# Two wide sums in place of four half-width ones in a Winograd middle step, with intermediates moved from PSUM to SBUF

### Which function is being tuned?

```python
# x: (16, 128, 64, 64) float32
def layer0(x):                       # g_pos, g_neg: (3, 128, 128, 3, 3)
    v = dac(x * input_factor)        # clip, round to 8 bits
    patches = unfold2d(pad(v), 3, 3)
    fv = patches + 0.1 * patches ** 3
    outs = [einsum('bctfyx,ocyx->btfo', fv, (g_pos - g_neg)[i]) for i in range(3)]
    mem = adc(outs[2])               # adc: round to steps of 2**-8, clip
    for i, bit in enumerate(reversed(range(3))):
        mem = mem + adc(outs[i]) * 2.0 ** bit
    return mem * output_factor + bias

def layer1(x):
    q, k, v = Wq @ x, Wk @ x, Wv @ x
    ek = exp(k)
    return Wm @ (q * ((exp(B) @ (ek * v)) / (exp(B) @ ek)))

x = x + layer0(group_norm(x))
x = x + layer1(group_norm(x))
```

### What does the change do?

In `mix_middle` the four sums and differences of 512 columns become one sum and one difference of 1,024 columns over both banks of A, both written to `duo`, which grows from 3 to 4 halves. The four operations behind them then read both inputs from `duo`; before, each read one input from A. The two operations that write A come ahead of the last one that writes `u`, and the waits on the end of the step go by `inner_made`, as that is now signalled last. In `ratio` the first product is written to `ekv` in SBUF and not to PSUM, so the second operation reads SBUF alone. The slot tables move: the ratio from slot 4 to 5 of its cycle, the low half of z from 7 to 6, the bias from slot 16 to 17, and the spread of the second normalisation's statistics from 14 to 13.

```diff
--- before.py
+++ after.py
@@ -48,8 +48,8 @@
 
 L2_PE = (1, 3, 6, 7)
 L2_ACT = (1, 3, 5, 8)
-L2_DVE = (2, 4, 6)
-L2_POOL = (7, 8)
+L2_DVE = (2, 5, 6)
+L2_POOL = (6, 8)
 X_STATS = (1, 3, 4, 6)
 X_SPREAD = 7
 X_GROUP = 9
@@ -57,9 +57,9 @@
 COMBINE = (21, 0)
 DOUBLE = (13, 33)
 RESIDUAL = (25, 7)
-BIAS = (16, 32)
+BIAS = (17, 32)
 X1_STATS = (28, 30, 9, 13)
-X1_SPREAD = 14
+X1_SPREAD = 13
 X1_GROUP = 15
 LOW = (28, 33, 7, 11)
 X1_MOMENTS = 15
@@ -124,8 +124,8 @@
 
         m2 = sb("m2", [P, 2, HALF])
 
-        duo = sb("duo", [P, 3, HALF])
-        duo_flat = duo[:, :, :].rearrange("p a n -> p (a n)")
+        duo = sb("duo", [P, 2, 2, HALF])
+        duo_flat = duo[:, :, :, :].rearrange("p a b n -> p (a b n)")
         delta = duo_flat[:, 0:PX].rearrange("p (t k c) -> p t k c", k=4, c=W)
         ab = duo_flat[:, PX:PX + HALF].rearrange("p (t e c) -> p t e c", e=2, c=W)
 
@@ -967,7 +967,7 @@
                     dve.wait_ge(tl_ready, nth(image, NG, g - 1))
                 if mixed:
 
-                    dve.wait_ge(mid_mixed, nth(mixed[0], STEPS, mixed[1]))
+                    dve.wait_ge(inner_made, nth(mixed[0], STEPS, mixed[1]))
                 at = g * ROWS
                 flat = duo_flat[:, 0:PX].rearrange("p (k w) -> p k w", w=W)
                 nc.vector.tensor_tensor(flat, f[:, at + 2:at + 2 + ROWS, :], f[:, at:at + ROWS, :], ALU.subtract
@@ -996,18 +996,18 @@
                 h, i = divmod(n, NP)
                 bank = A[n % 2]
                 rows = u[i].rearrange("p (t k c) -> p t k c", k=4, c=W)
-                minus, plus = duo[:, 0, :], duo[:, 1, :]
-
-                def tiles(t):
-                    return t.rearrange("p (t w) -> p t w", w=W)
+                plus, minus = duo[:, 0], duo[:, 1]
+
+                def tiles(t, k):
+                    return t[:, k, :].rearrange("p (t w) -> p t w", w=W)
 
                 dve.wait_ge(m2_copied, nth(p, STEPS, n))
                 dve.wait_ge(mid_ready, nth(p, STEPS, n))
 
                 if n:
-                    dve.wait_ge(mid_mixed, nth(p, STEPS, n - 1))
+                    dve.wait_ge(inner_made, nth(p, STEPS, n - 1))
                 elif prev:
-                    dve.wait_ge(mid_mixed, nth(p - 1, STEPS, STEPS - 1))
+                    dve.wait_ge(inner_made, nth(p - 1, STEPS, STEPS - 1))
                 for g, slot in enumerate(TRANSFORM):
                     if n * 6 - 2 < slot <= n * 6 + 4 and (nxt or g > 1):
                         dve.wait_ge(t_ready, nth(p if g > 1 else p + 1, NG, g))
@@ -1017,22 +1017,18 @@
                     dve.wait_ge(summed, nth(p, HALVES, h - 1))
                 if i == 1 and (prev or h):
                     dve.wait_ge(first_done, nth(p, HALVES, h - 1))
-
-                near, far = bank[:, 0, :], bank[:, 1, :]
-                nc.vector.tensor_tensor(minus, near, m2[:, 0, :], ALU.subtract)
-                nc.vector.tensor_tensor(plus, far, m2[:, 1, :], ALU.add).then_inc(plus_made, 1)
+                nc.vector.tensor_tensor(plus, bank[:, :, :], m2[:, :, :], ALU.add).then_inc(plus_made, 1)
+                nc.vector.tensor_tensor(minus, bank[:, :, :], m2[:, :, :], ALU.subtract).then_inc(minus_made, 1)
                 dve.wait_ge(plus_made, nth(p, STEPS, n))
-                nc.vector.tensor_tensor(near, near, m2[:, 0, :], ALU.add)
-                nc.vector.tensor_tensor(far, far, m2[:, 1, :], ALU.subtract).then_inc(minus_made, 1)
+                nc.vector.scalar_tensor_tensor(out=rows[:, :, 2], in0=tiles(plus, 1), scalar=4.0, in1=tiles(plus, 0),
+                                               op0=ALU.mult, op1=ALU.add)
                 dve.wait_ge(minus_made, nth(p, STEPS, n))
-                nc.vector.scalar_tensor_tensor(out=rows[:, :, 2], in0=tiles(plus), scalar=4.0, in1=tiles(near),
-                                               op0=ALU.mult, op1=ALU.add)
-                nc.vector.scalar_tensor_tensor(out=rows[:, :, 1], in0=tiles(far), scalar=2.0, in1=tiles(minus),
+                nc.vector.tensor_tensor(bank[:, 0, :], plus[:, 0, :], plus[:, 1, :], ALU.add)
+                nc.vector.scalar_tensor_tensor(out=bank[:, 1, :], in0=minus[:, 1, :], scalar=8.0,
+                                               in1=minus[:, 0, :], op0=ALU.mult, op1=ALU.add
+                                               ).then_inc(mid_mixed, 1)
+                nc.vector.scalar_tensor_tensor(out=rows[:, :, 1], in0=tiles(minus, 1), scalar=2.0, in1=tiles(minus, 0),
                                                op0=ALU.mult, op1=ALU.add).then_inc(inner_made, 1)
-                dve.wait_ge(inner_made, nth(p, STEPS, n))
-                nc.vector.tensor_tensor(near, near, plus, ALU.add)
-                nc.vector.scalar_tensor_tensor(out=far, in0=far, scalar=8.0, in1=minus, op0=ALU.mult, op1=ALU.add
-                                               ).then_inc(mid_mixed, 1)
 
             def combine_planes(p, h):
 
@@ -1068,9 +1064,9 @@
 
 
                 dve.wait_ge(guess_ready, nth(image, NG, k))
-                nc.vector.tensor_tensor(sums[w][0], sums[w][0], by_half(rec[w]), ALU.mult).then_inc(rec_ready, 1)
+                nc.vector.tensor_tensor(by_half(ekv[w]), sums[w][0], by_half(rec[w]), ALU.mult).then_inc(rec_ready, 1)
                 dve.wait_ge(rec_ready, nth(image, NG, k))
-                nc.vector.scalar_tensor_tensor(out=by_half(rec[w]), in0=sums[w][0], scalar=2.0, in1=by_half(rec[w]),
+                nc.vector.scalar_tensor_tensor(out=rec[w], in0=ekv[w], scalar=2.0, in1=rec[w],
                                                op0=ALU.subtract, op1=ALU.mult).then_inc(refined, 1)
                 dve.wait_ge(refined, nth(image, NG, k))
                 nc.vector.tensor_tensor(by_half(rec[w]), sums[w][1], by_half(rec[w]), ALU.mult).then_inc(ratio_ready, 1)
```

### Where does the old version spend its time?

The page is one execution under the profiler, slowest core; times in us unless marked ns, Lnnn a source line. Parts: engine busy times, 40 slices in busy tenths (PEclk is TensorE's granted clock), DMA queues, the critical chain, the costliest instruction groups (busy, mean ns, idle before and its releaser), DMA issues.

```text
span 1596.9 us, 22842 instructions
## 1 busy us (share of the span) xinstructions
PE 1467.8 (92%) x7792; PEld 619.8 (39%) x7792; DVE 1404.3 (88%) x2165; ACT 1097.2 (69%) x1451; POOL 644.9 (40%) x625
## 2 busy tenths in 40 slices
PE   1499999999999999999999999999999999999864
PEld 1244444344443434434343433434343443434321
DVE  4869899998989899998989998898999989898646
ACT  5456767776867777677776776777677768675344
POOL 2221335352544444353444534354453525544412
PEclk9699999999999999999999999999999999999987
DMA  5010111313222231323113132311313232112231
GB/s 199 1 53 14 40 27 37 102 48 106 54 64 70 54 105 28 106 53 100 46 42 104 29 105 56 104 42 41 105 29 104 54 106 54 45 36 53 54 79 53
DMA packets 29179, 103.85 MB, mean 65 GB/s; under 512 B 4032, under 2 KB 4224, under 8 KB 29056
## 3 DMA queue, kind: packets, MB, share of 16 engines
q1 hardware_dynamic: 20416, 70.86, 12.0%
q0 software_dynamic: 8640, 31.46, 10.4%
HBM read 37.29 MB, written 33.55 MB: 44 GB/s over the span
## 4 chain that ended last, share of the span: by engine, by line
PE 55%; DVE 27%; issue 9%; POOL 4%; ACT 4%; DMA 0%; DVEq 0%; POOLq 0%; SPq 0%; ACTq 0%
PE A L474 10%; PE A L476 9%; PE A L475 9%; PE B L474 5%; PE L L534 5%; PE B L475 5%; PE B L476 5%; PE L L565 3%; PE L L578 2%; DVE duo L973 2%; POOL zl L1277 2%; DVE duo L976 2%; DVE A L1025 1%; DVE uall L1028 1%; DVE t L985 1%
## 5 line engine op out<-in xcount | busy, mean ns | idle before, releaser
L1285 POOL TENSOR_TENSOR T<-t,T 128x512 f16<-128x512 f32 x192 | 248.4, 1320 | 563.9 <-ACT T L687 563.9
L474 PE MATMUL A<-T,WH 128*128 128x504 f16 (+1 forms) x1152 | 439.2, 381 | 1.0 <-ACT uall L729 1.0
L476 PE MATMUL A<-T,WL 128*128 128x504 f16 (+1 forms) x1152 | 437.6, 380 | 0.0
L475 PE MATMUL A<-T,WH 128*128 128x504 f16 (+1 forms) x1152 | 437.6, 380 | 0.0
L705 ACT ACTIVATE junk<-xr,shift 128x1024 f16<-128x1024 f32 x256 | 293.8, 1148 | 11.7 <-DVE xr L1058 4.5
L474 PE MATMUL B<-T,WH 128*128 128x504 f16 (+1 forms) x576 | 223.4, 388 | 30.9 <-POOL T L1285 20.5
L475 PE MATMUL B<-T,WH 128*128 128x504 f16 (+1 forms) x576 | 222.4, 386 | 0.0
L476 PE MATMUL B<-T,WL 128*128 128x504 f16 (+1 forms) x576 | 222.0, 385 | 0.0
L1277 POOL TENSOR_TENSOR zl<-shared,zh 128x512 f16<-128x512 f32 x120 | 157.1, 1310 | 131.2 <-ACT zh L749 120.8
L474 PEld LDWEIGHTS A<-T,WH 128*128 128x128 f16 x1152 | 115.2, 100 | 195.2 <-issue 82.7
L749 ACT ACTIVATE zh<-xr,bi,rs 128x1024 f16<-128x1024 f32 x61 | 75.5, 1238 | 152.0 <-PE L L534 148.0
(11 more groups left out here) (151 smaller groups left out, 2470.8 us busy)
## 6 DMA issues: line engine op xcount, KB each, us to landing
xr<-in_x_dram SPq DMA_DIRECT2D x64, 512.0 KB, 5.8
out_dram<-xr SPq DMA_DIRECT2D x64, 512.0 KB, 2.7
xr<-shared POOLq DMA_DIRECT2D x60, 512.0 KB, 4.6
xr<-in_L_conv_g_pos_dram SPq DMA_DIRECT2D x3, 576.0 KB, 10.5
xr<-in_L_conv_g_neg_dram SPq DMA_DIRECT2D x3, 576.0 KB, 11.2
xr<-in_L_conv_Wm_dram SPq DMA_DIRECT2D x2, 32.0 KB, 10.3
xr<-in_L_conv_Wq_dram SPq DMA_DIRECT2D x1, 32.0 KB, 11.4
xr<-in_L_conv_Wk_dram SPq DMA_DIRECT2D x1, 32.0 KB, 11.0
```

The source lines that it names most:

```text
L474: nc.tensor.matmul(to, wh, th, start=fresh and y == 1, stop=False, skip_group_check=True)
L475: nc.tensor.matmul(to, wh, tl, start=False, stop=False, skip_group_check=True)
L476: done = nc.tensor.matmul(to, wl, th, start=False, stop=y == 2, skip_group_check=True)
L1285: last = nc.gpsimd.tensor_tensor(low, t32[:, pair, :, :, :].rearrange("p t e w -> p (t e w)"), high, ALU.subtract)
```

### How fast was the old version?

| what | before |
|---|---|
| time, median of 3 (lowest to highest) | 1597.11 us (1596.16 to 1598.65) |
| profiled execution: its time; its span | 1598.65 us; 1596.9 us |
| mean granted TensorE clock | 0.978 |
| TensorE busy | 1467.8 us (92%) |
| VectorE busy | 1404.3 us (88%) |
| ScalarE busy | 1097.2 us (69%) |
| GpSimd busy | 644.9 us (40%) |
| chain that ended last, by engine | TensorE 55%, VectorE 27%, issue 9%, GpSimd 4%, ScalarE 4% |

### Faster or slower?

New time over old: 1.0292, so slower.

The change made the kernel slower: 1644.3 us, median of 4 (1643.44 to 1645.58), beside 1597.88 us for the kernel before on the same chip. The ratio is 1.0292, with a 95% interval of 1.0274 to 1.031. That lies outside the forecast range.

A forecast was written before the change was run, and what follows sets the result against it. TensorE was taken to bound the stage. From 1597 us, contention reaching TensorE added 12 us and the slots gave 5 us back: 1597 + 7 = 1604 us, range 1586 to 1626.

The forecast's parts named there:

- What bounds the stage: Stage the change touches: TensorE bounds it, busy 196.2 of 200 us at full clock; VectorE's 88% is not the limit by itself.
- What the change removes: Middle step: two of eight VectorE instructions go, 2 x 0.3 us less overlap per step, about 40 us of VectorE over 96 steps.
- Contention: VectorE operations with two SBUF inputs against GpSimd: about 6 us per image overlap, split evenly, 3 us on each engine.
- How much reaches TensorE: Through the low half of z: a quarter of GpSimd's 3 us, 0.75 us per image, 12 us in all.
- The slots: Low half of z one slot earlier gives part back, ratio one slot later takes some; balance 5 us back.
- the way in which the kernel could become faster: Earlier low half removes TensorE's waits on it, shorter chain absorbs the contention: 1587 us; faster was given 0.31.

### Why the prediction had the direction right and the size wrong

The kernel was forecast to be 7 us slower and was 46 us slower.

**The main cause.** The change moved four VectorE operations per step from one PSUM and one SBUF input to two SBUF inputs, and those and GpSimd's instructions delay one another. With the new middle step alone the kernel took 1675.0 us beside 1596.5, 5.0% more. With GpSimd's low halves made for 32 of 512 columns only, in both, the new step took 1555.8 us beside 1561.5, 0.4% less. And with the old step's eight operations in their old order, but two or four of them given a second SBUF input, it took 1656.6 and 1682.0 us. The whole change, at 1644.3 us, is that loss of 78 us less 32 us that its other parts, the slot tables and the ratio, give back. The cost reached TensorE in two ways: it waited longer for the low half of z, which GpSimd makes, and its clock fell after the longest of these waits.

**What bounds the stage: half right.** The prediction said that TensorE, busy 196.2 of 200 us at full clock, was the bound and VectorE at 88% not. That told how little could be gained, and rightly so: with GpSimd out of the way the new step saved 35 us of VectorE and 5.7 us of time. It did not tell how much could be lost. A full engine stays full only while its inputs come in time, and in the kernel after, TensorE fell to 190.6 of 200 us while VectorE rose from 186.8 to 190.7.

**What the change removes: near, but by a wrong sum.** Two operations of 1,024 columns were put at 1.22 us each and took 1.218 and 1.212. The saving was put at 2 x 0.3 us less overlap per step, 40 us of VectorE in all. Four operations of 0.69 us less two of 1.22 are only 0.32 us per step, 31 us over 96 steps. With GpSimd's work cut the saving was 35 us, so that 40 came close is in part luck.

**Contention: the mechanism was right, the size was halved.** The prediction took the overlap as chance: the four operations run for 14 us per image, and GpSimd was busy 43% of the time. It split the resulting 6 us evenly: 3 us per image, 48 us in all, on each engine. Measured on the kernel after: the four operations averaged 905 ns and not 690 as before, which is 83 us over 384 of them, and GpSimd's busy time rose by 94 us. Two things were left out. First, GpSimd's work is not spread evenly against VectorE's; with the new step alone its scaling of z went from a mean of 1,127 to 1,898 ns, of which 770 is its undisturbed length, while its subtraction for the rows' low half stayed at 1,320. Second, older operations with two SBUF inputs suffer too: the cubic term's (1,024 columns) went from 1,224 to 1,626 ns, though the change does not touch it.

**How much reaches TensorE: the step that failed most.** It was assumed that a quarter of GpSimd's delay reaches TensorE, 12 us in all, with nothing measured behind the quarter, and TensorE's clock was put at no cost. With the new step alone GpSimd's busy time rose by 114 us and the kernel took 78 us longer. TensorE's idle time grew by 57 us, half of GpSimd's delay, and the same matmuls kept it busy 19 us longer (1487.2 and 1467.8 us). The trace says by which way: in 1,200 us TensorE's wait for the low half of z rose from 14.1 to 62.8 us, and its busy time fell by as much (48.7 and 49.7 us). One wait of about 3.36 us per image had come, where the longest was 1.4 before, and after nine of the 13 such waits in the 1,200 us the granted clock fell to half for some microseconds. The waits before the change were the warning. The low half of z was already the last input to arrive, 26 times in that stretch at the weight loads, so there was no slack left to absorb more.

**The slots: wrongly weighed.** The prediction put the earlier low half and the later ratio at 5 us back in all, and named them as the way in which the kernel could become faster. Alone, the new tables cost 15 us (1611.5 us): the wait for the low half vanished, and a wait of 22.7 us for the ratio came. Together with the new step and ratio they gave 32 us back: TensorE's waits stayed under 1.7 us in the steady part, its clock stayed full there, and its busy time fell by 18 us to 1469.4. A slot table is worth something only beside the lateness that it answers. Of the 32 us the part of the ratio's own edit was not run apart; its second operation grew only from 692 to 741 ns on average, 3 us in all.

**The kernel after as a whole.** It shows less of the wait for z (19.2 us in the 1,200) and more of the others: 15.0 us for the ratio, 10.3 for the weighted values, 7.7 for the rows' low half. VectorE and GpSimd were both late, and the slot tables only chose which of their results TensorE waits for. How the loss divides between VectorE's own lengthening and GpSimd's stays open for this kernel: cutting GpSimd's work removes both together. For the new step without the new tables the traces put it on GpSimd, as VectorE there was busy less in the 1,200 us than before (1103.1 and 1114.7 us), and TensorE's longer wait for GpSimd's low half makes up nearly all of its added idle time there.

### What carries over to other kernels?

Before an intermediate is moved from PSUM to SBUF, look at what GpSimd does at that moment: in the kernel before, all 768 operations of the middle step had a PSUM input and took 675 to 700 ns, whatever GpSimd did; with two SBUF inputs one stretched to 1.65 us and held GpSimd up too. Fewer and wider instructions can lose to more and narrower ones that keep one input in PSUM. Price such a change at the consumer: if GpSimd's result is already the last input that TensorE waits for, expect much of the new delay to arrive (half of it did here, as idle time), and look whether the longer wait lowers TensorE's clock, which cost a third as much again; and retune the queue positions only together with the change that makes something late, since the same tables lost 15 us alone and belong to a part that gained 32 us here.

### What did the runs show of the hardware?

Two SBUF operands in place of two PSUM operands, with no other edit, cost 60 us or 3.8%; four cost 85 us or 5.4%. The loss is not in proportion to the number: the first two took most of it. TensorE's idle time grew by 51 us with two and by 59 us with four; its busy time, for the same matmuls, by 7.5 and by 24.5 us, so that most of what the second two added is its lower granted clock (0.975 on average with two, 0.966 with four, 0.978 before). Of GpSimd's instructions the scaling of 512 columns by itself suffered most, from a median of 773 ns in the kernel before to 2,052 ns with only the new step, while the subtraction that makes the rows' low half kept a mean of 1,320 ns in both the kernel before and the one with the new step alone. It is not always the same engine that loses. In the kernel before, one scaling took 2.89 us from 861.95 on while VectorE's two operations beside it kept their 1.22 us; at the place shown in the kernel after, both sides stretched, to 1.65 and 1.58 us. What decides it was not measured.

VectorE's two operations, then the medians of the scaling (minimum, median, maximum in ns), the kernel before first, then the new step alone:

```profile
862.01 1.22 DVE L950 SCALAR_TENSOR_TENSOR f<-f,q 128x1024 f32<-128x1024 f32 x1
863.14 1.22 DVE L973 TENSOR_TENSOR duo<-f 128x1024 f32<-128x1024 f32 x1
...
L1272 POOL TENSOR_SCALAR shared<-xr,rs,bi x124: 762/773/2889, 189.4 to 1575.7; 128x512 f32<-128x512 f32 x124
```

```profile
L1268 POOL TENSOR_SCALAR shared<-xr,rs,bi x124: 761/2052/3124, 188.3 to 1650.7; 128x512 f32<-128x512 f32 x124
```
